# Dense adjacency built for 8 destinations per window, with bf16 weight pieces and one-hots for 8 steps at a time

## The chip, the cores and the metric

The kernel runs on one core of a Trainium2 chip. The metric is device time in microseconds (us), the median of several executions.
## The reference

A graph network over 3125 nodes of 128 features and 100000 edges sorted by destination. The source of an edge is uniform; the destination is `3125 * u**2` of a uniform `u`, so low node numbers have many more edges than high ones. The first layer is three hops of a weighted sum; attention, an isomorphism layer and three principal-aggregation layers follow, each residual and normalised.

```python
def _spmm(edge_row, edge_col, edge_vals, emb):
    msgs = edge_vals[:, None] * emb[edge_col]
    return jax.ops.segment_sum(msgs, edge_row, num_segments=N_NODES)
for _ in range(3):
    emb = _spmm(dst, src, edge_weight, emb)
    acc = acc + emb
```

The kernel turns the edge list into two dense 3200 x 3200 matrices in DRAM: `C` (how often source s feeds destination d, kept by source) and `AT` (the summed edge weight, kept by destination). `AT` serves the three hops; `C` serves all later layers.

## The kernel before

Nodes are padded to 25 tiles of 128 (`NT`, `NP` = 3200), edges to 784 tiles of 128 (`ET`). Destinations are cut into windows of `WIN` = 16 (`NWIN` = 200; `PER` = 8 to a tile of destinations). A **step** is one tile of 128 edges seen by one window: a tile that straddles a window's end is visited again by the next one, so there are 781 + 200 = 981 steps (`STEPS`).

**The tables** (`windows_and_steps`, L45 to L232, a block of its own). DVE counts edge tiles that end below each window (L173) and below each node (L178, 25 times), which gives each window's last step and the range of each node. POOL fetches 25 gathers for the nodes' ends (L153) and then three gathers for each of 8 groups of 128 steps (L159: source, destination, weight). From these DVE makes a key (destination in the window times 25 plus source tile), the source within its tile and the weight; PE transposes them and ACT copies them out, so that each step is one column of the table `steps`. Node ends (`node_ends`) and segment starts (`pens`) go to DRAM, for much later layers.

**The matrices** (`build_adjacency`, L235 to L430, the next block). For each step DVE makes four matrices in a ring of 8 slots: the one-hot of the key over 400 cells in bf16 and again in f32 (L301, L302), the one-hot of the source in bf16 and the same times the weight in f32 (L303, L304). PE multiplies the bf16 pair into one PSUM bank and the f32 pair into another (L360, L361). After each step it compares the step number with the window's end (L363, a branch on its sequencer). Where a window ends it closes both banks with a 128 x 1 matmul of zeros each (`mark`, L341), counts, tests for the end of a tile (L369), reads the next window's end into a register (L372), waits until ACT has copied an earlier window, and opens two other banks. ACT copies both banks of a window (L403). At the end of a tile PE transposes the 25 blocks of weights (L351), ACT copies them (L409), and SP stores the tile of `C` and that of `AT`.

**The first hops** (`light_hops`, `spread`, L515). SP brings a 128 x 3200 tile of `AT` at a time into a ring of 3, PE multiplies; DVE and POOL are idle until the sum is copied out (L510).

The order is fixed in the code: one list of instructions per engine and block, semaphores between engines, and a barrier at the end of each block. The branch and the registers of the window logic run on PE's own sequencer, in line with its matmuls.

Of the kernel before, what the change touches and what calls it, by code (L numbers as in the profile page):

```python
# [4 lines left out]
FP32 = mybir.dt.float32  # L5
# [7 lines left out]
P = 128  # L13
# [8 lines left out]
WIN = 16  # L22
# [3 lines left out]
STEPS = N_EDGES // P + NWIN  # L26
SG = -(-STEPS // P)
CHUNK = 400
# [16 lines left out]
def windows_and_steps(nc, io, st):  # L45

    with ExitStack() as ctx:
# [3 lines left out]
        def sem(name):  # L52
            return ctx.enter_context(nc.semaphore(name))
# [4 lines left out]
        node_p1_i = sb("node_p1_i", [P, NT], INT32)  # L58
        node_p1 = sb("node_p1", [P, NT], FP32)
        step_i = sb("step_i", [P, SG], INT32)  # L60
        step_f = sb("step_f", [P, SG], FP32)
        win_thr_i = sb("win_thr_i", [P, 2], INT32)
        win_thr = sb("win_thr", [P, 2], FP32)
        win_tile = sb("win_tile", [P, 2], FP32)
        win_end_i = sb("win_end_i", [P, 2], INT32)
        ends_bi = sb("ends_bi", [P, NWIN], INT32)
        ends_b = sb("ends_b", [P, NWIN], FP32)
        node_tile = sb("node_tile", [P, NT], FP32)
        node_tile_i = sb("node_tile_i", [P, NT], INT32)
        node_rows_i = sb("node_rows_i", [P, NT, P], INT32)  # L70
        node_rows = sb("node_rows", [P, P], FP32)
        node_cnt = sb("node_cnt", [P, NT], FP32)
        end_f = sb("end_f", [P, NT], FP32)
        win_of = sb("win_of", [P, SG], FP32)
        tile_of = sb("tile_of", [P, SG], FP32)
        tile_of_i = sb("tile_of_i", [P, SG], INT32)
        src_s = sb("src_s", [P, SG, P], INT32)
        dst_s = sb("dst_s", [P, SG, P], INT32)
        wgt_s = sb("wgt_s", [P, SG, P], FP32)
        shi_i = sb("shi_i", [P, SG, P], INT32)  # L80
        slo_i = sb("slo_i", [P, SG, P], INT32)
        key_f = sb("key_f", [P, SG, P], FP32)
        slo_f = sb("slo_f", [P, SG, P], FP32)
        tabs = (key_f, slo_f, wgt_s)
        dst_cur = sb("dst_cur", [P, EP // P], INT32)
        dst_prev = sb("dst_prev", [P, EP // P], INT32)
        differs = sb("differs", [P, EP // P], FP32)
        pens = sb("start_pens", [P, 2, EP // P], BF16)
        zero_row = sb("zero_row", [1, P], FP32)
        psT = [ctx.enter_context(nc.psum_tensor(f"psT{i}", [P, 512], FP32)) for i in range(2)]  # L90

        s_const = sem("p0_const")
        s_last = sem("p0_last")
        s_dst = sem("p0_dst")
        s_chain = sem("p0_chain")
        s_wend = sem("p0_wend")
        s_wout = sem("p0_wout")
        s_wback = sem("p0_wback")
        s_nidx = sem("p0_nidx")
        s_ngat = sem("p0_ngat")  # L100
        s_sidx = sem("p0_sidx")
        s_sgat = sem("p0_sgat")
        s_end = sem("p0_end")
        s_eout = sem("p0_eout")
        s_pen = sem("p0_pen")
        s_pout = sem("p0_pout")
        s_tabs = sem("p0_tabs")
        s_tr = sem("p0_tr")
        s_ev = sem("p0_ev")
        s_zout = sem("p0_zero_out")  # L110

        with nc.Block() as block:
            @block.sync
            def _(sp):
                sp.dma_start(last_i[:, :], io["dst_last"].to_broadcast((P, ET))).then_inc(s_last, 16)
                sp.dma_start(dst_cur[:, :], io["dst_pad"][1:EP + 1].rearrange("(p c) -> p c", p=P)).then_inc(s_dst, 16)
                sp.dma_start(dst_prev[:, :], io["dst_pad"][0:EP].rearrange("(p c) -> p c", p=P)).then_inc(s_dst, 16)

                sp.wait_ge(s_wend, 1)
                with nc.allow_non_contiguous_dma(reason="256 words"):  # L120
                    sp.dma_start(st["win_ends"][0:2 * P].rearrange("(j p) -> p j", p=P), win_end_i[:, :]).then_inc(s_wout, 16)
# [4 lines left out]
                sp.wait_ge(s_pen, 2)  # L126
                for i in range(2):
                    sp.dma_start(st["pens"][i, :].rearrange("(p c) -> p c", p=P), pens[:, i, :]).then_inc(s_pout, 16)

                sp.wait_ge(s_end, 1)  # L130
                with nc.allow_non_contiguous_dma(reason="3200 words"):
                    sp.dma_start(st["node_ends"][P:P + NP].rearrange("(g p) -> p g", p=P), end_f[:, :]).then_inc(s_eout, 16)
                sp.wait_ge(s_eout, 16)
                sp.wait_ge(s_pout, 32)
                sp.wait_ge(s_wback, 32)

            @block.gpsimd
            def _(pool):
                pool.iota(node_p1_i[:, :], pattern=[[P, NT]], base=1, channel_multiplier=1).then_inc(s_const, 1)
                pool.iota(step_i[:, :], pattern=[[P, SG]], base=0, channel_multiplier=1).then_inc(s_const, 1)  # L140
                pool.iota(win_thr_i[:, :], pattern=[[P * WIN, 2]], base=WIN, channel_multiplier=WIN).then_inc(s_const, 1)
                pool.memset(st["ident"][:, :], 0.0).then_inc(s_const, 1)
                pool.wait_ge(s_const, 4)
                pool.affine_select(out=st["ident"][:, :], in_=st["ident"][:, :], compare_op=ALU.not_equal, fill=1.0,
                                   base=0, pattern=[[-1, P]], channel_multiplier=1).then_inc(s_const, 1)
                pool.iota(st["cell_iota"][:, :], pattern=[[1, CELLS]], base=0, channel_multiplier=0,
                          allow_small_or_imprecise_dtypes=True).then_inc(s_const, 1)
                pool.memset(st["ends_row"][0:1, NWIN + 1:NWIN + 2], 0).then_inc(s_const, 1)
                pool.memset(zero_row[:, :], 0.0).then_inc(s_const, 1)

                pool.wait_ge(s_nidx, 1)
                for g in range(NT):
                    pool.indirect_dma_start(out=node_rows_i[:, g, :], out_offset=None, in_=io["dst_tiles"],  # L153
                                            in_offset=bass.IndirectOffsetOnAxis(ap=node_tile_i[:, g:g + 1], axis=0)).then_inc(s_ngat, 16)

                pool.wait_ge(s_sidx, 1)
                for g in range(SG):
                    for table, rows in ((io["src_tiles"], src_s), (io["dst_tiles"], dst_s), (io["wgt_tiles"], wgt_s)):
                        pool.indirect_dma_start(out=rows[:, g, :], out_offset=None, in_=table,  # L159
                                                in_offset=bass.IndirectOffsetOnAxis(ap=tile_of_i[:, g:g + 1], axis=0)).then_inc(s_sgat, 16)  # L160

            @block.vector
            def _(dve):
                link = Chain(dve, s_chain)
                dve.wait_ge(s_const, 7)
                link(dve.tensor_copy(node_p1[:, :], node_p1_i[:, :]))
# [4 lines left out]

                for j in range(2):
# [4 lines left out]
                for g in range(NT):  # L177
                    link(dve.tensor_scalar(junk[:, :], last_f[:, :], node_p1[:, g:g + 1], 0.0, ALU.is_lt, ALU.add,  # L178
                                           accum_out=node_tile[:, g:g + 1]))
                dve.tensor_copy(node_tile_i[:, :], node_tile[:, :]).then_inc(s_nidx, 1)  # L180
# [7 lines left out]
                dve.tensor_scalar(tile_of_i[:, :], tile_of[:, :], float(ET - 1), None, ALU.min).then_inc(s_sidx, 1)  # L188

                dve.wait_ge(s_dst, 32)  # L190
                link(dve.tensor_tensor(differs[:, :], dst_cur[:, :], dst_prev[:, :], ALU.not_equal))
                dve.tensor_scalar(pens[:, 0, :], differs[:, :], -BIG, None, ALU.mult).then_inc(s_pen, 1)
                dve.tensor_scalar(pens[:, 1, :], differs[:, :], BIG, None, ALU.mult).then_inc(s_pen, 1)

                for g in range(NT):
                    dve.wait_ge(s_ngat, 16 * NT)
                    link(dve.tensor_copy(node_rows[:, :], node_rows_i[:, g, :]))
                    link(dve.tensor_scalar(junk[:, 0:P], node_rows[:, :], node_p1[:, g:g + 1], 0.0, ALU.is_lt, ALU.add,
                                           accum_out=node_cnt[:, g:g + 1]))
                dve.scalar_tensor_tensor(end_f[:, :], node_tile[:, :], float(P), node_cnt[:, :], ALU.mult, ALU.add).then_inc(s_end, 1)  # L200

                dve.wait_ge(s_sgat, 16 * 3 * SG)
                link(dve.tensor_scalar(shi_i[:, :, :], src_s[:, :, :], 7, None, ALU.arith_shift_right))
                link(dve.tensor_scalar(slo_i[:, :, :], src_s[:, :, :], P - 1, None, ALU.bitwise_and))
                link(dve.tensor_copy(slo_f[:, :, :], slo_i[:, :, :]))
                link(dve.scalar_tensor_tensor(key_f[:, :, :], dst_s[:, :, :], float(NT), shi_i[:, :, :], ALU.mult, ALU.add))
                link(dve.tensor_scalar(win_of[:, :], win_of[:, :], -float(CELLS), None, ALU.mult))
                for g in range(SG):
                    last = dve.tensor_scalar(key_f[:, g, :], key_f[:, g, :], win_of[:, g:g + 1], None, ALU.add)
# [1782 lines left out]
```

## Time and profile before

| what | value |
|---|---|
| median of 3 runs | 6737.56 us (6731.57 to 6748.27) |
| span of the profiled execution | 6734.6 us |
| tables block | 0 to 114.8 us |
| matrices block, with its last stores | 114.8 to 1325 us |
| first hop | 1335 to 1480 us |
| busy over the span | PE 70%, DVE 61%, POOL 37%, ACT 30% |

The page gives no time of its own for the profiled execution beyond its span; the span lies 3.0 us under the median of the runs. Row 2 of the page cuts the span into slices of 168 us; the tables and matrices are the first eight.
### The profile page before, as it was taken

How to read it: one execution, taken by the hardware profiler on the slowest of the kernel's cores; microseconds unless marked ns; L12 is line 12 of the kernel's file. 1: busy time of each engine (PE TensorE's matmuls, PEld its weight loads, DVE VectorE, ACT ScalarE, POOL GpSimd, SP SyncE). 2: the span in 40 equal slices, each digit the busy share in tenths (PEclk: the TensorE clock that was granted, in tenths of full speed). 3: DMA queues.
4: the chain of work that ended last, by engine and by line, in shares of the span. 5: the costliest groups of instructions: out<-in, count | busy, mean ns of one | idle time of the engine just before them, and what ended most of it. 6: DMA issues, size and time to landing. Idle time of an engine off the chain costs nothing. (4 is left out here: it accounts for less than half of the span.)

```text
span 6734.6 us, 78542 instructions
## 1 busy us (share of the span) xinstructions
PE 4694.9 (70%) x18462; PEld 2700.1 (40%) x18463; DVE 4130.7 (61%) x8100; ACT 2050.2 (30%) x3560; POOL 2483.9 (37%) x3086
## 2 busy tenths in 40 slices
PE   3999888799720377778467777766676766776675
PEld 1455444455410122224344444444444434444443
DVE  6998877500179999990355555555555554555556
ACT  0012222200122577761233233133333323333322
POOL 2000000000000000000277777647777746777772
PEclk9999999899855799999788888888888888888887
DMA  1012222377433111106477777547778746778782
GB/s 30 19 58 71 79 84 81 130 270 276 159 117 117 63 54 58 55 23 244 134 245 247 243 246 248 177 144 247 241 248 245 247 119 199 245 245 246 246 249 70
DMA packets 673434, 1097.40 MB, mean 163 GB/s; under 512 B 70232, under 2 KB 532802, under 8 KB 650578
## 3 DMA queue, kind: packets, MB, share of 16 engines
q1 hardware_dynamic: 592928, 929.20, 40.6%
q0 software_dynamic: 80432, 167.34, 10.0%
q8 instruction: 33, 0.54, 0.0%
q14 instruction: 39, 0.32, 0.0%
q10 hardware_dynamic: 2, 0.00, 0.0%
HBM read 699.10 MB, written 397.17 MB: 163 GB/s over the span
## 5 line engine op out<-in xcount | busy, mean ns | idle before, releaser
L1338 POOL DMA_INDIRECT gathered<-P,gather_idx x2352 | 2235.4, 950 | 627.5 <-issue 573.2
L1463 DVE TENSOR_TENSOR_SCAN running<-pen_rows,running,ps 128x512 f32<-128x512 bf16 x1170 | 1434.0, 1267 | 3.6 <-issue 0.5
L1510 ACT COPY run_rows<-ps 128x512 f32<-128x512 f32 x1176 | 631.0, 588 | 2121.2 <-PE ps L1350 2104.4
L1380 PE MATMUL ps<-span_counts,powers 128*128 128x448 f32 x2100 | 1034.4, 622 | 37.4 <-DVE update L1447 13.1
L1387 PE MATMUL ps<-ident,gathered 128*128 128x128 f32 x2352 | 430.6, 313 | 838.1 <-DMA gathered<-P,gather_idx 834.9
L986 PE MATMUL ps<-gat_share,gat_message 128*32 128x400 f32 x1600 | 563.0, 507 | 562.1 <-DVE gat_message L950 561.8
L1409 DVE COPY gather_idx<-src_cols 128x4 int32 (+1 forms) x600 | 117.8, 198 | 1330.5 <-PE ps L1387 1306.8
L361 PE MATMUL ps_windows<-cells_a,rows_a 128*128 128x400 f32 x1962 | 859.3, 520 | 0.0
L906 POOL PARTITION_ALL_REDUCE gat_best_all<-gat_best_all x1 | 0.4, 377 | 2159.3 <-issue 2159.3
L1387 PEld LDWEIGHTS ps<-ident,gathered 128*128 128x128 f32 x2352 | 304.3, 159 | 1219.4 <-DMA gathered<-P,gather_idx 1023.5
L1350 PE MATMUL ps<-ident,running 128*128 128x128 f32 x4704 | 737.4, 309 | 30.1 <-DVE running L1463 29.0
L1350 PEld LDWEIGHTS ps<-ident,running 128*128 128x128 f32 x4704 | 639.3, 161 | 45.2 <-issue 34.8
L534 PE MATMUL ps<-ring,stat 128*128 128x400 f32 x1600 | 547.8, 506 | 69.8 <-DMA ring<-AT 40.6
L986 PEld LDWEIGHTS ps<-gat_share,gat_message 128*32 128x32 f32 x1600 | 169.5, 111 | 956.0 <-DVE gat_message L950 634.0
L1380 PEld LDWEIGHTS ps<-span_counts,powers 128*128 128x128 f32 x2100 | 426.7, 226 | 303.7 <-issue 264.4
L534 PEld LDWEIGHTS ps<-ring,stat 128*128 128x128 f32 x1600 | 308.7, 193 | 307.2 <-DMA ring<-AT 41.2
L301 DVE TENSOR_SCALAR cells_c<-cell_iota,step_now 128x400 bf16<-128x400 f16 x981 | 317.2, 323 | 182.3 <-PE ps_windows L361 181.3
L302 DVE TENSOR_SCALAR cells_a<-cell_iota_f,step_now 128x400 f32<-128x400 f32 x981 | 419.3, 427 | 0.0
L361 PEld LDWEIGHTS ps_windows<-cells_a,rows_a 128*128 128x128 f32 x1962 | 343.8, 194 | 162.2 <-issue 148.0
L873 DVE CUSTOM_DVE_ANT_0 gat_best_junk<-gat_a_dst,gat_pen 128x3200 bf16<-128x3200 f32 x100 | 346.7, 3488 | 52.0 <-issue 52.0
L403 ACT COPY stage_c<-ps_windows 128x400 f32<-128x400 f32 x200 | 98.4, 492 | 906.8 <-PE ps_windows L341 906.8
L1100 POOL MEMSET src_cols<- 128x16 int32 x1 | 0.1, 111 | 990.8 <-POOLq L636 990.8
(282 smaller groups left out, 5343.5 us busy)
## 6 DMA issues: line engine op xcount, KB each, us to landing
extremes<-run_rows SPq DMA_DIRECT2D x588, 512.0 KB
pen_rows<-pens SPq DMA_DIRECT2D x294, 512.0 KB
ring<-AT SPq DMA_DIRECT2D x75, 1600.0 KB, 7.5
ring<-C SPq DMA_DIRECT2D x75, 1600.0 KB, 6.7
span_counts<-C SPq DMA_DIRECT2D x525, 224.0 KB, 4.4
C<-stage_c SPq DMA_DIRECT2D x25, 1600.0 KB, 7.1
AT<-stage_t SPq DMA_DIRECT2D x25, 1600.0 KB, 6.2
gathered<-P,gather_idx POOLq DMA_INDIRECT x2352
```

The source lines that it names most:

```text
L301: dve.tensor_scalar(cells_c[:, slot, :], st["cell_iota"][:, :], col(0), None, ALU.is_equal)
L302: dve.tensor_scalar(cells_a[:, slot, :], iota_f[:, :], col(0), None, ALU.is_equal)
L361: pe.matmul(ps[:, bass.ds(at + SUMS, CELLS)], rows_a[:, slot, :], cells_a[:, slot, :], start=False, stop=False, skip_group_check=True).the ...
L534: last = pe.matmul(banks(st)[:, c, :], stat[:, slot, :], ring[:, slot, c * CHUNK:(c + 1) * CHUNK], start=isinstance(t, int) and t == 0, st ...
L873: dve.tensor_tensor_reduce(out=junk[:, h, :], in0=a_dst[:, h, :], in1=pen[:, slot, :], scale=1.0, scalar=-3e38, op0=ALU.subtract, op1=ALU. ...
L986: last = pe.matmul(banks(st)[h * HD:(h + 1) * HD, c, :], message[:, h % 2, :], share[:, h % 2, c * CHUNK:(c + 1) * CHUNK], start=isinstanc ...
L1338: pool.indirect_dma_start(out=got[:, u, q, :], out_offset=None, in_=st["P"], in_offset=bass.IndirectOffsetOnAxis(ap=idx[:, u, q:q + 1], ax ...
L1350: last = pe.transpose(ps[:, BACK + 2 * parity + i, q * P:(q + 1) * P], run[:, parity, i, q * P:(q + 1) * P], st["ident"][:, :])
L1380: last = pe.matmul(ps[:, SUM + i, 0:SPAN], powers[:, u % 2, i, :], counts[:, u, :], start=start, stop=isinstance(turn, int) and turn == TU ...
L1387: last = pe.transpose(ps[:, IN + u % 2, q * P:(q + 1) * P], got[:, u, q, :], st["ident"][:, :])
L1463: last = dve.tensor_tensor_scan(run[:, u % 2, i, :], pen[:, half, i, u % 2 * EI:(u % 2 + 1) * EI], ps[:, IN + u % 2, :], start, ALU.add, op)
L1510: act.copy(rows[:, u, :, i, :], ps[:, BACK + 2 * (u % 2) + i, :].rearrange("p (q f) -> p q f", f=FEAT)).then_inc(s_rows.sem, 1)
```

## The change

It touches the two blocks that build the matrices, and the first hop.

- A window has 8 destinations: 400 windows, 200 cells, 16 windows to a tile, and 781 + 400 steps, rounded up to 1184.
- The weighted matrix is no longer made by source and transposed. A **lane** is (destination in the window, source's block of 256), 104 lanes in all; the step's product of lanes by the one-hot in a block of 256 sources is already the layout of `AT`, and is stored as `A_blocks` (windows x 104 x 256). `AT` is a view of it with rows 3328 long, of which 3200 are loaded.
- The weight is split into three bf16 numbers whose sum is the f32 weight; there are three matmuls of 256 columns, one for each piece, in place of one f32 matmul of 400.
- `C` cells and `A` block of a window share one bank; there are four banks, three opened ahead. One `mark` closes and one opens. The next end is read one window earlier.
- DVE makes one-hots for 8 steps in one two-tensor operation. The step's number is kept twice in the table, and read in pairs (innermost dimension of two, then a step of 0). Seven operations make 8 steps.
- The tables are made in batches of 4 groups, from one gather a group (source, destination and weight in one row of 384 words). Node ends and segment starts leave this block: `mark_nodes` makes them on DVE and POOL beside the first hop, with its DMAs on POOL's queue.

```diff
-WIN = 16
+WIN = 8
-STEPS = N_EDGES // P + NWIN
+GRP = 8
+STEPS = -(-(N_EDGES // P + NWIN) // (2 * GRP)) * 2 * GRP
+PIECES = 3
+BLOCK = 256
+LANES = WIN * -(-NP // BLOCK)
...
-                    dve.tensor_scalar(cells_c[:, slot, :], st["cell_iota"][:, :], col(0), None, ALU.is_equal)
-                    dve.tensor_scalar(cells_a[:, slot, :], iota_f[:, :], col(0), None, ALU.is_equal)
-                    dve.tensor_scalar(rows_c[:, slot, :], st["cell_iota"][:, 0:P], col(1), None, ALU.is_equal)
-                    dve.tensor_scalar(rows_a[:, slot, :], iota_f[:, 0:P], col(1), col(2), ALU.is_equal, ALU.mult).then_inc(s_made, 1)
+                def of_step(table, at, n):
+                    return table[:, bass.ds(at, GRP), :].unsqueeze(2).to_broadcast((P, GRP, n // 2, 2))
+                def make(g, half):
...
+                    dve.tensor_tensor(lane, iota(LANES), of_step(st["lane2"], at, LANES), ALU.is_equal).then_inc(s_onehot, 1)
+                    dve.tensor_tensor(in_pairs(rows[:, slots, :]), iota(P), of_step(st["lo2"], at, P), ALU.is_equal)
+                    dve.tensor_tensor(in_pairs(cells[:, slots, :]), iota(CELLS), of_step(st["key2"], at, CELLS), ALU.is_equal)
+                    dve.tensor_tensor(in_pairs(blocks[:, slots, :]), iota(BLOCK), of_step(st["in_block2"], at, BLOCK), ALU.is_equal)
+                    dve.wait_ge(s_onehot, g + 1)
+                    for i in range(PIECES):
+                        last = dve.tensor_tensor(in_pairs(lanes[:, 1 + i, slots, :]), lane, of_step(st["w2"][:, i, :, :], at, LANES), ALU.mult)
+                    last.then_inc(s_made, 1)
...
+                def close_window(at):
+                    mark(at, False).then_inc(s_win, 1)
+                    pe.reg_mov(ends_at, next_end)
+                    w = pe.snap(window, min_val=0, max_val=NWIN - 1)
+                    pe.load(next_end, st["ends_row"][0:1, bass.ds(w + 3, 1)])
+                    pe.reg_add(bank, bank, 512)
+                    pe.reg_alu(bank, bank, 512 * BANKS - 1, ALU.bitwise_and)
+                    pe.reg_alu(opened, bank, 1024, ALU.bitwise_xor)
+                    pe.wait_ge(s_free, w + AHEAD)
+                    mark(pe.snap(opened, min_val=0, max_val=512 * (BANKS - 1)), True)
+                    pe.reg_add(window, window, 1)
                 def step(k, slot):
-                    pe.wait_ge(s_made, k + 1)
-                    at = pe.snap(half, min_val=0, max_val=512)
-                    pe.matmul(ps[:, bass.ds(at, CELLS)], rows_c[:, slot, :], cells_c[:, slot, :], start=False, stop=False, skip_group_check=True)
-                    pe.matmul(ps[:, bass.ds(at + SUMS, CELLS)], rows_a[:, slot, :], cells_a[:, slot, :],
-                              start=False, stop=False, skip_group_check=True).then_inc(s_used, 1)
+                    at = pe.snap(bank, min_val=0, max_val=512 * (BANKS - 1))
+                    pe.matmul(ps[:, bass.ds(at, CELLS)], rows[:, slot, :], cells[:, slot, :], start=False, stop=False, skip_group_check=True)
+                    for i in range(PIECES):
+                        last = pe.matmul(ps[0:LANES, bass.ds(at + CELLS, BLOCK)], lanes[:, 1 + i, slot, :], blocks[:, slot, :],
+                                         start=False, stop=False, skip_group_check=True)
                     with pe.If_eq(ends_at, k + 1):
...
-            spread(nc, st, st["AT"], x, et)
+        if hop == 0:
+            with ExitStack() as ctx:
+                spread(nc, st, st["AT"], x, et, mark_nodes(nc, io, st, ctx))
```

## Rows read from the trace of the kernel before

**Rows 1.** Stretches of the span: length, then busy us of each engine (instructions), granted clock, DMA.
```profile
0.00:115.00 115.00, 4.91 (x24) 3.89 (x25) 55.74 (x173) 4.94 (x9) 48.82 (x61) 1.00 0.25 43
...
115.00:287.00 172.00, 163.00 (x540) 73.82 (x541) 171.93 (x726) 7.28 (x18) 0.00 (x0) 0.99 0.00 0
287.00:912.00 625.00, 561.15 (x2347) 313.02 (x2346) 550.13 (x2299) 136.56 (x299) 0.00 (x0) 0.98 0.20 68
912.00:1313.00 401.00, 335.05 (x1461) 187.59 (x1458) 280.60 (x1148) 115.22 (x253) 0.00 (x0) 0.97 0.26 90
...
1335.00:1480.00 145.00, 137.43 (x400) 77.39 (x400) 0.13 (x1) 7.35 (x26) 0.00 (x0) 0.95 0.77 283
```

**Rows 2.** The same stretches, only L360, one matmul and one load a step.
```profile
115.00:287.00 172.00, 56.81 (x167) 16.07 (x167) 0.99 0.00 0
287.00:912.00 625.00, 182.34 (x536) 52.72 (x536) 0.98 0.20 68
912.00:1313.00 401.00, 96.25 (x278) 27.31 (x278) 0.97 0.26 90
```

**Rows 3.** Waits of DVE from 912 to 1313: total us, times, longest.
```profile
DVE cells_c L301 <- PE ps_windows L361: 106.8, 76, 7.3
```

**Rows 4.** Timeline of PE, start and us: first matmuls of windows.
```profile
1007.29 0.34 PE L360 MATMUL ps_windows<-cells_c,rows_c 128*128 128x400 bf16 x1
1007.47 0.89 PE L361 MATMUL ps_windows<-cells_a,rows_a 128*128 128x400 f32 x2
...
1011.33 0.34 PE L360 MATMUL ps_windows<-cells_c,rows_c 128*128 128x400 bf16 x1
...
1015.21 0.34 PE L360 MATMUL ps_windows<-cells_c,rows_c 128*128 128x400 bf16 x1
...
1018.66 0.34 PE L360 MATMUL ps_windows<-cells_c,rows_c 128*128 128x400 bf16 x1
```

**Rows 5.** Lines of PE's sequencer, 912 to 1313: count, ns min/median/max.
```profile
L358 PEldq ALU_OP  x239: 36/36/36, 917.3 to 1301.0; - x120
...
L359 PEldq FUSED_REGOPS  x278: 44/49/49, 917.4 to 1310.5; - x139
...
L361 PEldq FUSED_REGOPS  x278: 52/52/52, 917.6 to 1310.6; - x139
...
L363 PEldq COMPARE_BRANCH  x278: 66/207/214, 917.7 to 1310.8; - x139
...
L369 PEldq COMPARE_BRANCH  x88: 66/213/327, 920.7 to 1311.5; - x88
...
L372 PEldq TENSOR_LOAD <-ends_row x88: 297/304/962, 916.0 to 1309.8; - x88
```

**Rows 6.** The branch at the end of a much later loop.
```profile
L1307 PEldq COMPARE_BRANCH  x105: 76/207/219, 3357.6 to 6574.0; - x105
...
L1307 DVEq COMPARE_BRANCH  x105: 50/56/80, 3358.4 to 6575.1; - x105
```

**Rows 7.** Timeline of PE: four marks in a row.
```profile
1000.52 0.24 PE L341 MATMUL ps_windows<-zero_b 128*128 128x1 bf16 x4
```

**Rows 8.** Groups of DVE by line: busy us, mean ns, idle before.
```profile
L301 DVE TENSOR_SCALAR cells_c<-cell_iota,step_now 128x400 bf16<-128x400 f16 x981 | 317.2, 323 | 182.3 <-PE ps_windows L361 181.3
L303 DVE TENSOR_SCALAR rows_c<-cell_iota,step_now 128x128 bf16<-128x128 f16 x981 | 248.9, 254 | 0.0
L680 DVE TENSOR_SCALAR buf_b<-buf_b,node_cols 128x3200 f32<-128x3200 f32 x1 | 1.9, 1886 | 0.0
L962 DVE TENSOR_TENSOR gat_exp<-gat_exp,norm_work 128x3200 f32<-128x3200 f32 x50 | 174.5, 3491 | 0.0
```

**Rows 9.** The tables block: groups, then the moment the last gather has landed.
```profile
L178 DVE TENSOR_SCALAR_CACHE_REDUCE cmp_junk<-last_f,node_p 128x784 f32<-128x784 f32 x25 | 25.7, 1029 | 0.9
L153 POOL DMA_INDIRECT node_rows_i<-in_dst_tiles,node_tile_i x25 | 24.6, 983 | 39.9 <-DVE node_tile_i L180 32.6 <-issue 7.3
...
103.36 0.69 DVE L203 TENSOR_SCALAR shi_i<-src_s 128x1024 int32<-128x1024 int32 x1 [17.26 <-DMA wgt_s<-in_wgt_tiles,tile_of_i]
```

More of the change, by code:

```diff
@@ L45, in windows_and_steps @@
 def windows_and_steps(nc, io, st):
+    BATCHES = [(lo, min(lo + 4, SG)) for lo in range(0, SG, 4)]
     with ExitStack() as ctx:
@@ L84, in windows_and_steps @@
[L84 to L94, printed above, removed]
@@ new lines, in windows_and_steps @@
+        part_i = sb("src_parts", [P, 4, 4, P], INT32)
+        columns = sb("column_rows", [P, 4, SG, P], FP32)
+        rest1 = sb("weight_rest1", [P, 4 * P, 2], FP32)
+        rest2 = sb("weight_rest2", [P, 4 * P, 2], FP32)
+        psT = ctx.enter_context(nc.psum_tensor("psT", [P, 8, 512], FP32))
+        tables = [st[name] for name in ("key2", "lane2", "lo2", "in_block2")]
+        s_const, s_last, s_chain, s_wend, s_wout, s_wback = (sem(n) for n in ("const", "last", "chain", "wend", "wout", "wback"))
@@ new lines, in windows_and_steps, with cols, paired, turned @@
+        s_sidx, s_keys, s_tr, s_cols, s_split = (sem(n) for n in ("sidx", "keys", "turned", "columns_out", "pieces_out"))
+        s_sgat = [sem(f"edges_in{g}") for g in range(SG)]
+        def cols(b):
+            lo, hi = BATCHES[b]
+            return lo * P, hi * P
+        def paired(buf, b):
+            lo, hi = cols(b)
+            return buf[:, lo:hi, :]
+        def turned(b, i):
+            lo, hi = cols(b)
+            return psT[:, (5 * b + i) % 8, 0:hi - lo].unsqueeze(2).to_broadcast((P, hi - lo, 2))
@@ L147, in _ @@
                           allow_small_or_imprecise_dtypes=True).then_inc(s_const, 1)
[L148 to L154, printed above, removed]
+                pool.memset(st["ends_row"][0:1, NWIN + 1:NWIN + 4], 0).then_inc(s_const, 1)
@@ L212, in _ @@
+                keys(0)
+                for b in range(1, len(BATCHES)):
+                    keys(b)
+                    split(b - 1)
+                split(len(BATCHES) - 1)
             @block.tensor
             def _(pe):
-                pe.wait_ge(s_const, 5)
-                pe.wait_ge(s_tabs, 1)
-                for n in range(3 * SG // 4):
-                    if n >= 2:
-                        pe.wait_ge(s_ev, n - 1)
-                    for q in range(4):
-                        i, g = divmod(4 * n + q, SG)
-                        last = pe.transpose(psT[n % 2][:, q * P:(q + 1) * P], tabs[i][:, g, :], st["ident"][:, :])
-                    last.then_inc(s_tr, 1)
+                pe.wait_ge(s_const, 4)
@@ new lines, in _ @@
+                for b in range(len(BATCHES)):
+                    lo, hi = BATCHES[b]
+                    pe.wait_ge(s_keys, b + 1)
+                    for i in range(5):
+                        n = 5 * b + i
+                        if n >= 8:
+                            before, which = divmod(n - 8, 5)
+                            if which < 4:
+                                pe.wait_ge(s_cols, 4 * before + which + 1)
+                            else:
+                                pe.wait_ge(s_split, before + 1)
+                        for q, g in enumerate(range(lo, hi)):
+                            row = columns[:, i, g, :] if i < 4 else edges[:, g, 2, :].bitcast(FP32)
+                            last = pe.transpose(psT[:, n % 8, q * P:(q + 1) * P], row, st["ident"][:, :])
+                        last.then_inc(s_tr, 1)
@@ L306, in work @@
-                def work(turn, slots, first=False):
-                    for slot in range(slots):
-                        if slot % HALF == 0:
-                            dve.wait_ge(s_now, 2 * turn + slot // HALF + 1)
-                        if not first:
-                            dve.wait_ge(s_used, (turn - 1) * RING + slot + 1)
-                        make(slot)
-                        if slot == 0:
-                            if not first:
-                                dve.wait_ge(s_made, turn * RING)
-                            columns(turn, 1)
-                        elif slot == HALF and slots == RING:
-                            dve.wait_ge(s_made, turn * RING + HALF)
-                            columns(turn + 1, 0)
@@ L324, in _, with iota @@
-                columns(0, 0)
-                work(0, RING, True)
-                with dve.Fori(1, STEPS // RING) as turn:
-                    work(turn, RING)
-                work(STEPS // RING, STEPS % RING)
+                def iota(n):
+                    return st["cell_iota"][:, 0:n].rearrange("p (a b) -> p a b", b=2).unsqueeze(1).to_broadcast((P, GRP, n // 2, 2))
+                def of_step(table, at, n):
+                    return table[:, bass.ds(at, GRP), :].unsqueeze(2).to_broadcast((P, GRP, n // 2, 2))
@@ L330, in _ @@
+                make(0, 0)
+                make(1, 1)
+                with dve.Fori(1, STEPS // SLOTS) as turn:
+                    for half in range(2):
+                        dve.wait_ge(s_used, turn * 2 + half - 1)
+                        make(turn * 2 + half, half)
             @block.tensor
             def _(pe):
-                half = pe.alloc_register("window_half")
+                bank = pe.alloc_register("window_bank")
+                opened = pe.alloc_register("opened_bank")
@@ L333, in _ @@
                 window = pe.alloc_register("window")
-                left = pe.alloc_register("windows_left_in_tile")
-                tile_no = pe.alloc_register("tile_no")
                 ends_at = pe.alloc_register("window_ends_at")
+                next_end = pe.alloc_register("next_window_ends_at")
                 def mark(at, start):
-                    for off in (0, SUMS):
-                        last = pe.matmul(ps[:, bass.ds(at + (off + CELLS), 1)], zero_b[:, :], zero_b[:, 0:1], start=start, stop=not start, skip_group_check=True)
-                    return last
@@ L344, in transposes @@
-                def transposes():
-                    t = pe.snap(tile_no)
-                    pe.wait_ge(s_free, (t + 1) * PER * 2 + AHEAD)
-                    for b in range(TB):
-                        pe.wait_ge(s_trc, t * TB + b + 1)
-                        for q in range(min(4, NT - 4 * b)):
-                            last = pe.transpose(ps_t[b % 2][:, q * P:(q + 1) * P], stage_a[:, 4 * b + q, :], st["ident"][:, :])
-                        last.then_inc(s_tr, 1)
-                    pe.reg_add(tile_no, tile_no, 1)
-                    pe.reg_mov(left, PER)
@@ L356, in step @@
-                def step(k, slot):
-                    pe.wait_ge(s_made, k + 1)
-                    at = pe.snap(half, min_val=0, max_val=512)
-                    pe.matmul(ps[:, bass.ds(at, CELLS)], rows_c[:, slot, :], cells_c[:, slot, :], start=False, stop=False, skip_group_check=True)
-                    pe.matmul(ps[:, bass.ds(at + SUMS, CELLS)], rows_a[:, slot, :], cells_a[:, slot, :],
-                              start=False, stop=False, skip_group_check=True).then_inc(s_used, 1)
-                    with pe.If_eq(ends_at, k + 1):
-                        mark(at, False).then_inc(s_win, 1)
-                        pe.reg_add(window, window, 1)
-                        pe.reg_alu(half, half, 512, ALU.bitwise_xor)
-                        pe.reg_add(left, left, -1)
-                        with pe.If_eq(left, 0):
-                            transposes()
-                        w = pe.snap(window, min_val=1, max_val=NWIN)
-                        pe.load(ends_at, st["ends_row"][0:1, bass.ds(w + 1, 1)])
-                        pe.wait_ge(s_free, w * 2)
-                        mark(pe.snap(half, min_val=0, max_val=512), True)
+                    return pe.matmul(ps[:, bass.ds(at + MARK, 1)], zero_b[:, :], zero_b[:, 0:1], start=start, stop=not start, skip_group_check=True)
@@ L376, in _ @@
                 pe.wait_ge(s_zero, 1)
-                pe.reg_mov(half, 0)
+                pe.reg_mov(bank, 0)
                 pe.reg_mov(window, 0)
-                pe.reg_mov(left, PER)
-                pe.reg_mov(tile_no, 0)
                 pe.load(ends_at, st["ends_row"][0:1, 1:2])
-                mark(pe.snap(half, min_val=0, max_val=512), True)
-                with pe.Fori(0, STEPS // RING) as turn:
-                    for slot in range(RING):
-                        step(turn * RING + slot, slot)
@@ L386, in _ @@
-                for k in range(STEPS // RING * RING, STEPS):
-                    step(k, k % RING)
+                pe.load(next_end, st["ends_row"][0:1, 2:3])
+                for i in range(BANKS - 1):
+                    mark(i * 512, True)
+                with pe.Fori(0, STEPS // SLOTS) as turn:
+                    for slot in range(SLOTS):
+                        if slot % GRP == 0:
+                            pe.wait_ge(s_made, turn * 2 + slot // GRP + 1)
+                        step(turn * SLOTS + slot, slot)
@@ L411, in _ @@
-                tile(0, 0, True)
-                tile(1, 1, True)
+                        act.wait_ge(s_win, t * PER + j + 1)
+                        if j == 0 and stored is not None:
+                            act.wait_ge(s_cout[parity], stored)
+                            act.wait_ge(s_aout[parity], stored)
+                        at = j % BANKS * 512
+                        act.copy(stage_c[:, parity, :, j * WIN:(j + 1) * WIN], ps[:, at:at + CELLS].rearrange("p (d s) -> p s d", s=NT))
@@ L427, in _ @@
-                over_tiles(sp, tile)
+                    sp.dma_start(st["A_blocks"][bass.ds(t * PER, PER), :, :].rearrange("w l b -> l w b"), stage_a[:, parity, :, :]).then_inc(s_aout[parity], 16)
+                with sp.Fori(0, NT // 2) as half:
+                    store(half * 2, 0)
+                    store(half * 2 + 1, 1)
+                store(NT - 1, 0)
                 for i in range(2):
                     sp.wait_ge(s_cout[i], 16 * ((NT + 1 - i) // 2))
-                    sp.wait_ge(s_tout[i], 16 * ((NT + 1 - i) // 2))
+                    sp.wait_ge(s_aout[i], 16 * ((NT + 1 - i) // 2))
@@ L490, in dyn_tile, with empty_banks @@
     return buf[0:rows, bass.ds(t * width, width)]
-def empty_banks(nc, block, st, out, ready, count):
+def empty_banks(nc, block, st, out, ready, count, beside=None):
     sig = st["sig"]
@@ L507, in _ @@
     def _(dve):
+        if beside:
+            beside(dve)
         if count:
@@ L512, in empty_banks, with spread @@
     return scalar
-def spread(nc, st, matrix, xn, out):
+def spread(nc, st, matrix, xn, out, beside=None):
     sig, ring, stat = st["sig"], st["ring"], st["stat"]
@@ L537, in _ @@
             in_ring(pe, RING, multiply)
-        empty = empty_banks(nc, block, st, out, used, NT)
+        if beside:
+            @block.gpsimd
+            def _(pool):
+                beside[0](pool)
+        empty = empty_banks(nc, block, st, out, used, NT, beside and beside[1])
         @block.scalar
```

322 lines of the change are left out of this document (160 added, 162 removed).

## The prediction
> **What bounds the kernel now.** I read the stretches first. The two blocks that change end at 1325 of 6734.6 us; the layers behind them are not edited, so every term is sought in this part. The tables take 115 us, with DVE busy for 56 and POOL for 49 of them [rows 1]: a chain with waits, not a full engine. The matrices follow in three stretches. Row counts of L360 give the steps: 167 in the first 172 us, 536 in the next 625, 278 in the last 401 [rows 2]. That is 1.03, 1.17 and 1.44 us a step, although each step has the same work. In the first stretch DVE is busy for 171.93 of 172 us: DVE bounds it, at 1.03 us a step [rows 1]. In the last DVE waits 106.8 us, for PE to give back slots [rows 3]. PE it is, then, but not PE's array: what grows is not the step but the share of windows (8, 104 and 88 of them, so 21, 5 and 3 steps a window).
>
> The timeline shows it. The window that begins at 1007.29 has 4 steps and lasts 4.04 us; the one at 1015.21 has 3 and lasts 3.45 [rows 4]. The difference is one step, 0.59 us (I take 0.60), which is less than the array needs for it, and what is left, 3.45 - 3 x 0.60 = 1.65 us, is the price of closing a window. The window at 1011.33 also has 3 steps but holds the end of a turn of the loop: 3.88 us, so that edge costs 0.43. This is the pace of PE's instruction sequencer. Each step issues an ALU_OP (36 ns), two FUSED_REGOPS (49 and 52) and a COMPARE_BRANCH (207, or 66 where the window ends) [rows 5]: 344 ns busy, the other 0.26 us is issue between them. Closing reads a register from memory (304 ns), has a second branch (213) and some nine short operations [rows 5]. So the sparse two thirds of the build are bound by issue, and there more windows cost more.
>
> **The change part by part.**
>
> *One step on PE.* The new step has the same four sequencer operations: the step number, the bank's address, the address behind the cells, the branch. The three weight matmuls share one address; that an expression used twice is computed once is seen in the step number, which the wait on L358 computes and the branch on L363 uses with no ALU_OP of its own [rows 5]. Two load-and-matmul pairs are added. Four marks in a row take 0.24 us, of which one alone is 0.17, so a pair adds 0.025 us of issue [rows 7]. New step: 0.60 + 2 x 0.025 = 0.65 us. Were each address computed again, it would be 0.2 us more (two operations of 0.1). The array has 200 + 3 x 256 = 968 columns to stream; L360 streams 400 in 0.18 us (the next matmul starts at 1007.47 [rows 4]), so 0.44 us a step: beside the issue, not on top of it. At half the granted clock, 1.2 GHz, it is 0.87, still hidden where windows are short (1.74 us for two steps against a window of 2.55) and about level with the issue in the first stretch.
>
> *Closing a window.* Removed: the tile test with its branch (0.213), one of the mark's address operations at each end, the counter. Added: a register move, two bank operations, one count. By durations of the same kinds [rows 5] the listed operations fall from about 0.95 to 0.70 us, and one operation fewer issues at some 0.08. I take 1.25 us in place of 1.65, with 1.15 and 1.50 as ends. The register load stays: read a window early, it still holds the sequencer for its 304 ns.
>
> *The loop of PE.* Steps are the old count plus one for each added window: 175, 640 and 366 (and 3 of padding); windows 16, 208 and 176. Turns of 16 steps cost 0.43 each, waits on a group of 8 one short operation (0.1).
> - First stretch: 175 x 0.65 + 16 x 1.25 + 7 = 141 us, before 172.
> - Second: 640 x 0.65 + 208 x 1.25 + 25 = 701, before 625.
> - Third: 366 x 0.65 + 176 x 1.25 + 15 = 473, before 401.
>
> Together 1315 against 1198: +117 us. The old loop's sum by the same prices, 981 x 0.60 + 200 x 1.65 + 53, is 972 plus 25 ends of tiles, so the old kernel hides part of its issue behind DVE's 1.03 us; the new one hides nothing and has twice the windows.
>
> *DVE.* Eight steps are 8 x (104 + 128 + 200 + 256 + 3 x 104) = 8000 elements in seven operations. The trace has no two-tensor operation on 16-bit data. In f32 one takes 3491 ns for 3200, 1.09 ns an element; one-tensor operations run at 0.25 ns in 16 bit ((323 - 254) / 272 between L301 and L303) and at up to 0.59 in f32 [rows 8]. Ends: 0.52 ns by that ratio, 1.09 without it. I take 0.52, since all operands are 16 bit: 4.2 + 7 x 0.1 = 4.9 us, 0.61 a step, just under PE's 0.65 and far under it where windows close. So DVE is hidden everywhere; at 1.09 it is 1.18 a step and bounds the first two stretches.
>
> *ACT* is busy 115 us for the last 88 windows [rows 1], 1.3 us each, for 800 columns and the transposes; with 200 + 256 columns and none it stays well under a window's 2.55. Hidden.
>
> *The tables.* Leaving: 25 counts of 1.03 and 25 gathers at 1.27 us with their issue, on the path to the table gathers [rows 9]; 24 table gathers become 10. Index ready near 31 us (two more counts, ten longer reductions, a second trip of 512 words through DRAM) in place of a POOL queue that is free at 35 + 32 = 67; ten gathers and landing to 47, where before the last lands at 103.36 [rows 9]. The arithmetic behind it grows: some 7 us of keys and 5 of splitting for a batch of 4 groups, on DVE in a row, two and a half batches, the first from 39: it ends near 71 (60 to 80). Gain 114.8 - 71 = 43 us.
>
> *Beside the first hop* DVE and POOL are free for 145 us [rows 1]. `mark_nodes` is 26 us of counts, 32 of gathers, some 17 of second counts (25 pairs of short operations under 0.7 us), loads and a store of 3200 single words: about 105. Hidden, with +3 us for DMAs it shares; the cost if it outlasts the hop is up to 20. The first group of 8 starts the loop 3 us later and the last tile's transposes give 3 back: 0.
>
> **Sum.** 6734.6 + 117 - 43 + 3 = 6811.6, against the span of the execution; with the 3.0 us by which the runs' median lies above it, 6815 us, 1.2% slower.
>
> A rule of the Trainium skill speaks for less. Its page "Advanced Engine Details and Errata", section Control Flow Timing, gives about 108 ns for a compare-and-branch. The rows have 207 for one that jumps on PE and 66 for one that falls through; by the page's figure, as an estimate, the 784 jumps would cost 0.1 us less each.
>
> **The rivals.**
>
> *A, faster: the jump gets cheap.* The branch of a step now jumps over some 20 instructions, not over a hundred with transposes inlined. If a short jump costs PE what falling through does (66 and not 207 ns), 784 x 0.141 = 110 us go: 6705. For it: DVE's branch takes 56 [rows 6]. Against: PE's takes 207 at the end of quite another loop as well [rows 6], so distance doesn't seem to matter. It turns the sign once a jump costs under 110 ns. Chance 0.12, and 0.05 for a jump at half of 207 ns, which saves 784 x 0.10 = 78 us and ends at 6737, no change.
>
> *B, faster: issue isn't the limit.* If the sequencer's operations ran beside the array, DVE's 0.61 us would set 1184 x 0.61 + 15 = 737: 6237 us. For it: within a long window steps follow at the array's pace. Against: 3 and 4 steps differ by less than the array's time for one [rows 4]. Chance 0.06.
>
> *C, slower: DVE at 1.09 ns.* 1.18 us a step makes 207 and 755 of the first two stretches, +120: 6935. For it: pairs repeated with a step of 0 are an odd pattern, and no row shows one. Against: the ratio in rows 8. The page "VectorE: DVE Perf Modes", section on the perf-mode tiers, gives a two-tensor operation twice the f32 rate in 16 bit; no run here shows that yet. Chance 0.11.
>
> *D, slower: each matmul computes its address.* 1184 x 0.2 = +237: 7052. The single ALU_OP speaks against it. Chance 0.04.
>
> **How the numbers follow.** The forecast holds 0.62, mostly between 6760 and 6880 (closing 1.15 to 1.50, tables 60 to 80, step 0.62 to 0.70). Changes within 0.3%, about 20 us, can't be told from none. Faster: B, most of A: 0.15. Same: the half price, the rest of A and the forecast's low end: 0.11. Slower: 0.74. The range runs from A to C, 6705 to 6935; B, D and the tails are left out.
>
> **What would show it.** PE's step in a window of many steps at 0.65 us with COMPARE_BRANCH still at 207 ns; a window of two steps at 2.55; no FUSED_REGOPS beyond two a step; DVE idle a quarter to half of the time, waiting for PE; its seven operations together 4.9 us for 8 steps; the matrices starting near 71 us; first hop unchanged near 145. A branch near 70 ns, or a loop below 1200 us, makes it wrong.

## The result and the profile after

The changed kernel takes 6837.82 us (median of 4 runs, 6833.27 to 6841.58), against 6737.91 for the kernel before beside it: ratio 1.0144, 95% interval 1.0129 to 1.0158. It is slower, by 100 us where 78 were forecast. Two later kernels turned out to be the same program (below); their medians, 6826.74 and 6831.26, are 92 and 96 us above the 6735.17 of the kernel before beside them. The profiled execution spans 6838.0 us.

Block by block, between the barriers of the two traces: tables 114.0 to 69.5 (-44.6), matrices 1210.5 to 1339.8 (+129.3), first hop 147.0 to 155.7 (+8.7), everything behind it +10.0; together +103.4. The last item is scatter: in the trace of one of the repeats the part behind the first hop takes 5248.6 us, 4 less than before.

The stretches of the trace after, as in [rows 1]: length, busy us of PE, PEld, DVE, ACT and POOL, granted clock, DMA share, GB/s.

```profile
0.00:70.00 70.00, 11.42 (x50) 10.26 (x51) 42.40 (x99) 10.86 (x13) 11.01 (x20) 1.00 0.12 37
70.00:210.00 140.00, 115.22 (x734) 71.60 (x734) 108.84 (x162) 9.79 (x33) 0.00 (x0) 0.99 0.00 0
210.00:910.00 700.00, 531.30 (x2976) 388.47 (x2976) 378.92 (x560) 124.46 (x416) 0.00 (x0) 0.71 0.24 62
910.00:1395.00 485.00, 352.77 (x1829) 262.76 (x1829) 213.13 (x315) 105.91 (x354) 0.00 (x0) 0.57 0.30 77
1419.00:1575.00 156.00, 140.10 (x400) 78.31 (x400) 45.51 (x133) 8.74 (x26) 29.50 (x34) 0.93 0.81 284
```

The cuts lie where step 175 and step 815 begin, so the three middle rows are the prediction's stretches of 175, 640 and 366 steps (with 3 of padding); L310, the count matmul, runs 175, 640 and 369 times in them.

140, 700 and 485 us were forecast as 141, 701 and 473. DVE, full in the first stretch before, has slack in all three. PE's sequencer in the last stretch, as in [rows 5] (count, ns min/median/max, first and last start):

```profile
L309 PEldq FUSED_REGOPS  x369: 44/44/50, 910.1 to 1393.7; - x185
...
L312 PEldq FUSED_REGOPS  x369: 46/52/52, 910.3 to 1393.8; - x185
...
L316 PEldq COMPARE_BRANCH  x369: 66/207/208, 910.5 to 1394.0; - x185
L316 PEldq ALU_OP  x346: 32/32/36, 910.4 to 1393.9; - x173
...
L299 PEldq TENSOR_LOAD <-ends_row x176: 298/303/1440, 912.6 to 1391.4; - x176
```

The same four operations a step as before. Median distances from one start to the next: L309 to L312 128 ns, L312 to the ALU_OP of L316 130, that to the branch 96, a taken branch to the next step 265: 0.62 us a step. A window of two steps with a fast load and no loop edge, on PE's timeline (start and us):

```profile
1028.53 0.34 PE L310 MATMUL ps_windows<-cells,rows 128*128 128x200 bf16 x1
...
1029.33 0.37 PE L310 MATMUL ps_windows<-cells,rows 128*128 128x200 bf16 x1
...
1030.89 0.34 PE L310 MATMUL ps_windows<-cells,rows 128*128 128x200 bf16 x1
```

2.36 us, where 2.55 were forecast; less two steps of 0.62, closing costs 1.12.

DVE, two groups of the build (busy us, mean ns, idle before):

```profile
L269 DVE TENSOR_TENSOR blocks<-cell_iota,step_in_block 128x2048 bf16<-128x2048 f16 x148 | 180.3, 1218 | 0.0
...
L266 DVE TENSOR_TENSOR lanes<-cell_iota,step_lane 128x832 bf16<-128x832 f16 x148 | 87.6, 592 | 604.0 <-PE ps_windows L312 604.0
```

DVE waits for PE for 604 us. The two groups give its rate: (1218 - 592) / (2048 - 832) = 0.51 ns an element.

### The profile page after: what moved, and what is told of

It is laid out like the page before. It is cut to its first block and busy times, and to the rows that moved or that the text cites. A ratio compares the mean times of both kernels' runs of the same rounds, so it can differ in the third digit from the quotient of the medians.

```text
span 6838.0 us, 79655 instructions
## 1 busy us (share of the span) xinstructions
PE 4637.8 (68%) x19657; PEld 2858.5 (42%) x19658; DVE 3861.2 (56%) x5025; ACT 2034.4 (30%) x3790; POOL 2482.7 (36%) x3079
## 5 line engine op out<-in xcount | busy, mean ns | idle before, releaser
L1399 PE MATMUL ps<-span_counts,powers 128*128 128x448 f32 x2100 | 1019.4, 614 | 38.2 <-DVE update L1466 13.0
L312 PE MATMUL ps_windows<-blocks,lanes 128*104 128x256 bf16 x3552 | 827.6, 363 | 0.9
L312 PEld LDWEIGHTS ps_windows<-blocks,lanes 128*104 128x104 bf16 x3552 | 500.3, 169 | 57.5 <-issue 4.4
L343 ACT COPY stage_c<-ps_windows 128x200 f32<-128x200 f32 x400 | 130.5, 326 | 1082.1 <-PE ps_windows L293 1082.1
L266 DVE TENSOR_TENSOR lanes<-cell_iota,step_lane 128x832 bf16<-128x832 f16 x148 | 87.6, 592 | 604.0 <-PE ps_windows L312 604.0
L310 PE MATMUL ps_windows<-cells,rows 128*128 128x200 bf16 x1184 | 375.7, 317 | 49.8 <-issue 25.6
```

Source lines behind the costliest of these rows:

```text
L310: pe.matmul(ps[:, bass.ds(at, CELLS)], rows[:, slot, :], cells[:, slot, :], start=False, stop=False, skip_group_check=True)
L312: last = pe.matmul(ps[0:LANES, bass.ds(at + CELLS, BLOCK)], lanes[:, 1 + i, slot, :], blocks[:, slot, :], start=False, stop=False, skip_gr ...
L343: act.copy(stage_c[:, parity, :, j * WIN:(j + 1) * WIN], ps[:, at:at + CELLS].rearrange("p (d s) -> p s d", s=NT))
L1399: last = pe.matmul(ps[:, SUM + i, 0:SPAN], powers[:, u % 2, i, :], counts[:, u, :], start=start, stop=isinstance(turn, int) and turn == TU ...
```

## Experiments

Theory: PE's sequencer issues one instruction after another through the whole build, and the doubled number of windows (with 203 more steps) is the loss. Rivals: the array (its clock fell to 0.57), ScalarE's copies, DVE's one-hots. The groups by line spoke for ScalarE: L293, the opening mark, has idle time put down to its copies:

```profile
L293 PE MATMUL ps_windows<-zero_b 128*128 128x1 bf16 x803 | 150.5, 188 | 281.1 <-ACT stage_a L344 206.0 <-issue 72.0
```

**Less array work.**
```diff
-                    for i in range(PIECES):
+                    for i in range(1):
```

> Leaves out two of the three matmuls of the weighted matrix in every step (one piece of the weight instead of three); everything else, VectorE's work too, stays. If TensorE's issue sets the build's time and a further weights-load and matmul pair costs the queue nothing (L312 to L316 took 130 ns with three pairs): 6838 us, within 10. By the 0.025 us per pair that the prediction took: 1184 steps x 2 x 0.025 = 59 us less, 6779. If the array is what the build waits for, 512 of 968 columns go, 0.21 us a step at 2.4 GHz and 0.43 at 1.2: 250 to 500 us less, 6340 to 6590. If ScalarE's copies or VectorE's one-hots set it: 6838.

6826.49 us (6823.68 to 6829.4), as the two repeats of the changed kernel. The stretches, same columns:

```profile
69.00:209.00 140.00, 106.26 (x385) 49.81 (x385) 109.03 (x163) 9.79 (x33) 0.00 (x0) 0.50 0.00 0
209.00:905.00 696.00, 430.16 (x1691) 212.11 (x1691) 378.92 (x560) 124.18 (x414) 0.00 (x0) 0.50 0.24 62
905.00:1390.00 485.00, 266.23 (x1097) 135.30 (x1097) 213.17 (x315) 106.18 (x354) 0.00 (x0) 0.50 0.30 76
```

With half of the weight loads and matmuls gone, 140, 696 and 485 us again, now at 1.2 GHz throughout (0.50). So neither the array nor its clock sets the pace from step 175 on. In the first stretch the lower clock makes up for the lesser work (PE is busy for 106 us, before 115), so the array is not tested there; the extra branch below tests it. A further pair costs the queue nothing that shows: the matrices are 4 us shorter for 2368 pairs fewer, and L312 to L316 still takes 130 ns.

**More issue, first attempt.** One register addition a step, and one register load a closing:
```diff
+                    pe.reg_add(spent, spent, 1)
...
+                    pe.load(spent, st["ends_row"][0:1, bass.ds(w + 3, 1)])
```

> One more register addition on TensorE in every step, nothing else. If the issue sets the time everywhere in the build: 1184 x 0.097 us = 115 us more, 6953. If it sets it only in a part, less by that part. If the array, ScalarE or VectorE sets it: 6838, within 10.

> One more register load on TensorE at every closing of a window (400 of them), of the same word. If the issue sets the time: 400 x 0.36 us (the median of a load) = 144 us more, 6982; with the mean of 0.56 us, 224 more, 7062. If the array, ScalarE or VectorE sets it: 6838, within 10.

6826.74 and 6831.26 us. They say nothing on the theory: neither trace has the added instructions. The compiler left them out, most likely because the register is never read; the load of the second attempt, whose register is read, stays. They served as repeats, so further gains are counted from 6830.

**More issue, second attempt.**
```diff
+                    with pe.If_eq(next_end, 100000):
+                        mark(at, False)
                     with pe.If_eq(ends_at, k + 1):
```

> One more compare-and-branch on TensorE in every step, on a condition that never holds (so it is taken past the one matmul in it). If the issue sets the time in the whole build: 1184 steps x 0.265 us (pitch of a taken branch) = 314 us more than the 6830 of the changed kernel, 7144. If the issue sets it only in the thinner part of the list (some half of the steps): 150 more, 6980. If the array, ScalarE's copies or VectorE's one-hots set it: 6830, within 10.

```diff
+                    pe.load(spent, st["ends_row"][0:1, bass.ds(w + 2, 1)])
...
+                with pe.If_eq(spent, 0):
+                    mark(0, False)
```

> One more register load in every closing of a window, of another word, into a register that is read behind the loop, so that the instruction stays in the program; with it comes one address calculation. If the issue sets the time: 400 x (0.123 + 0.36) = 193 us more than 6830, 7023; with slow loads in the mean (0.56) 273 more, 7103. If the array, ScalarE or VectorE sets it: 6830, within 10.

7149.14 us (7143.97 to 7161.23) and 7054.94 us (7051.18 to 7055.96): +319 and +225. PE's sequencer has 1184 more branches in the first of the two:

```profile
L316 PEldq COMPARE_BRANCH  x1184: 200/200/328, 74.2 to 1705.3; - x198
```

And 400 more loads in the second:

```profile
L301 PEldq TENSOR_LOAD <-ends_row x400: 296/298/1385, 101.9 to 1614.2; - x134
```

The stretches with the extra branch, cut at the same steps:

```profile
69.00:255.00 186.00, 138.29 (x734) 81.87 (x734) 108.80 (x162) 9.19 (x31) 0.00 (x0) 0.80 0.00 0
255.00:1123.00 868.00, 634.01 (x2977) 393.44 (x2976) 378.79 (x560) 124.87 (x417) 0.00 (x0) 0.54 0.20 50
1123.00:1706.00 583.00, 388.99 (x1829) 243.94 (x1829) 213.07 (x315) 106.09 (x354) 0.00 (x0) 0.50 0.25 64
```

The matrices grow by 312 us, 0.264 for each branch, the whole distance between two starts, and by 0.26 to 0.27 a step in each of the three stretches (46, 168 and 98 us): no part of it fell beside a wait. With the extra load they grow by 223 us, 0.56 a closing. That is the load in full too: the 193 us of the expectation's fast load, and 35 more, since the slow loads take 114 us over the fast ones in its trace and 79 without the extra load; 228 in all. So ScalarE's name on the idle time of L293 is only that of the last semaphore event; had PE waited for its copies, part of the extra load, which stands just ahead of that mark, would have been hidden there.

**Sixteen destinations again, the rest of the change kept.** Blocks of 400 make 16 x 8 = 128 lanes; counts and weights get a bank each.
```diff
-WIN = 8
+WIN = 16
-BLOCK = 256
+BLOCK = 400
...
+                    for column in (CELLS, BANK + BLOCK):
+                        last = pe.matmul(ps[:, bass.ds(at + column, 1)], zero_b[:, :], zero_b[:, 0:1], start=start, stop=not start, skip_group_check=True)
```

> Everything of the change but the eight destinations: 16 destinations to a window again, rows of the weighted matrix in blocks of 400, so that 16 x 8 lanes fill the partitions; counts and weights have a bank each, and each bank its own mark. If the issue sets the time: 992 steps x 0.62 + 200 closings x 1.45 (1.2 and two more marks of 0.13) + 62 turns x 0.43 + 124 group waits x 0.1 = 944 us, with some 20 for VectorE in the dense part and 25 for slow loads 990 against 1320: 6505 us (6460 to 6570). If the array sets it: 1600 columns a step, 0.67 us at 2.4 GHz (hidden) but 1.33 us at 1.2 GHz, 1320 us or more: 6840 to 7000. If VectorE takes 1.09 ns per element and not 0.52: 12.5 us for eight steps, some 1500 us: 7000. If the number of windows is nothing to the loss (only the form of the step is): 6838 less 192 steps x 0.62 = 6720.

> The kernel with 16 destinations to a window and blocks of 400, with the block number of an edge rounded as it should be (one more VectorE operation for each of two batches in the tables, some 1 us): 6478 us, within 10, by the theory that the issue sets the time; none of the rivals says other than before.

> The same with one mark at the closing of a window and not two (the two at the opening stay). If the issue sets the time: 200 x 0.124 us = 25 us less than with two, 6454. If not: no difference from x_win16b, within 10.

6477.53 us; in this first form the block number came out one too high in the upper half of a block, so those edges are missing from the weighted matrix; the amount of work is the same. With the number rounded down: 6481.16 us (6478.16 to 6484.78), ratio to before 0.962, interval 0.9604 to 0.9636. With one closing mark: 6462.36 (6457.06 to 6469.09), 0.9595, interval 0.9579 to 0.9611: the two intervals overlap, but the medians lie 19 us apart and the matrices 17.6, where 25 were expected. In the trace of the last one DVE is busy for 178 of the 184 us from 66 to 250, so it sets the pace there, and part of the marks is probably hidden behind it. The stretch of its matrices:

```profile
58.00:1042.00 984.00, 781.38 (x4574) 431.69 (x4574) 812.77 (x870) 177.53 (x401) 0.00 (x0) 0.99 0.26 83
```

The whole loss hangs on the eight destinations. From x_win16b to the changed kernel the matrices grow by 339 us. 192 more steps at 0.62 are 119, and 200 more closings at 1.35 (the mean, worked out below) are 270; x_win16b has two further marks in each of its 200 closings, 50 us at the expected price and 35 at the measured one. The sum is 339 to 354; it leaves out the stretch where DVE sets the pace of x_win16b, and no run separates the steps from the closings. Everything else in the change is a gain, 255 us against the kernel before with the same 200 windows. The array streams 1600 columns a step here, against 968, and is busy for 781 of 984 us, at a granted clock of 0.99.

**The moved node ends alone**, put into the kernel before (one line of the edit; the others move the code that it calls):
```diff
+                spread(nc, st, st["AT"], x, et, mark_nodes(nc, io, st, ctx))
```

> The kernel before with one part of the change alone: node ends and segment starts are worked out beside the first hop and not in the tables' block; windows of 16, one-hots, weights and transposes as before. By the prediction's terms: tables 43 us less, first hop 3 more: 6735 - 40 = 6695. By the trace of the changed kernel the hop pays 9: 6701. If the moved work is only paid elsewhere: 6735.

6707.22 us (6696.29 to 6708.0), ratio 0.9952, interval 0.9936 to 0.9969: 34 us less. In its trace the tables are 46.5 us shorter and the hop 9.0 longer. DMA totals of the first hop in the kernel before:

```profile
DMA packets 3601, 40.98 MB, mean 279 GB/s; under 512 B 400, under 2 KB 400, under 8 KB 400
```

And with the moved work:

```profile
DMA packets 4883, 44.25 MB, mean 284 GB/s; under 512 B 992, under 2 KB 992, under 8 KB 1680
```

The hop moves at the same rate and carries 3.27 MB more, 11.5 us at 284 GB/s. That fits the 9.0, and the tiles of the matrix land in 8.8 us after their issue and not in 7.7 (medians); but no run changed the bytes alone.

**The slow register loads.** Of 402 loads in the changed kernel 102 take 0.6 to 1.5 us. Of the 110 loads during which packets of a DMA are under way 102 take over 0.45 us, of the other 292 one does. The kernel before has such slow loads too: 45 of 200, 26 us more in all. Two groups of L299, from 930 to 957 us, where no store is under way, and from 957 to 975, where one tile's are:

```profile
L299 PEldq TENSOR_LOAD <-ends_row x10: 299/302/308, 931.5 to 956.0; - x10
...
L299 PEldq TENSOR_LOAD <-ends_row x5: 783/973/1384, 958.3 to 971.7; - x5
```
```diff
+                    sp.dma_start(st["A_copy"][bass.ds(t * PER, PER), :, :].rearrange("w l b -> l w b"), stage_a[:, parity, :, :]).then_inc(s_aout[parity], 16)
```

> The weighted blocks of every tile are stored a second time, to memory that nothing reads, behind their first store on the same queue; no instruction of TensorE, VectorE or ScalarE changes. In the trace of the changed kernel 102 of 402 register loads on TensorE take 0.8 to 1.5 us and not 0.30, 79 us more in all, and those looked at fall together with the stores of a tile (some 14 of 33 us). If the stores slow the loads and the issue sets the time: 7 us more of stores a tile, 2.5 windows of 1.3 to 1.5 more slow loads, so 25 x 2.5 x 0.77 = 48 us and 7 for the last store: 6885 (6860 to 6900). If the slow loads have another cause, or the issue isn't what the build waits for: only the last store, 6837.

6886.94 us (6883.49 to 6888.79). 153 loads are slow in place of 102, and the matrices are 55.5 us longer; the excess of the slow loads over 0.303 us goes from 79 to 125 us, which is 46 of them. The other 9 pass behind the last matmul, with the last store.

## Why the prediction was right, point by point

- **What bounds the build.** Right: issue, in all three stretches. The extra branch and the extra load were paid in full.
- **A step**, put at 0.65: 0.62. The two further pairs, sized at 0.025 each from marks in a row [rows 7], are free, since they lie inside the 130 ns that the sequencer spends there anyway, with one pair or three. 1184 x 0.03 = 36 us too much.
- **A closing**, put at 1.25: some 1.14 with a fast load (1.12 in the window shown; 1.15 as the rest of the loop's 1319 us), at the low end of 1.15 to 1.50. But I took 304 ns for every load; the maximum of 962 stood in the same row [rows 5] and I passed it over. The slow quarter adds 79 us, 0.20 a closing: 1.35 in the mean, 40 us too little.
- **The loop**: 1315 forecast, 1319 from the first count matmul to the last. The errors of the step and of the closing cancel; that is luck, and the match of the stretches is better than the terms deserve. (Of the 140 us of the first stretch 5 pass before the first matmul.) Against the loop before, 1194 by the same measure and not 1198, it is +125.
- **The ends of the block**, put at 0: +4. The loop starts 3 us later, as said, but the last tile gave nothing back: from the last step to the barrier 15.9 us, before 14.6.
- **The tables**, 71 us: 70.2. Right.
- **The first hop**, +3: +9. The work is hidden on DVE and POOL, as said; that the hop pays in shared DMA fits the bytes and is not shown by itself. The size was a guess without a row: 3.27 MB over the hop's own rate would have given 11.
- **DVE**, 4.9 us for eight steps: 4.61 from one first operation to the next (70.33 to 74.94 us). The 0.52 ns taken for 16-bit data holds, 0.51 and not 1.09. But it does not follow from the ratio that was named: 0.25 to 0.59 [rows 8] makes 0.46 of 1.09, and 0.52 is nearer to a half of it. With 0.46 DVE would have been hidden just as well. The Trainium skill's page "VectorE: DVE Perf Modes", section The perf-mode tier table, has two-tensor operations in 16 bit at twice the f32 rate; this trace agrees, pairs with a step of 0 included.
- **Rival A** falls: the branch over some 20 instructions takes 207 ns as before. **B** falls with the extra branch. **C** falls with DVE's rate. **D** falls: two FUSED_REGOPS a step.
- **The sum**: +77 forecast, +103 between the two spans. Of the 26 us between them 10 are the scatter behind the hop, 8 the loop (4 of them the old loop, taken 4 too long), 6 the hop and 4 the ends, less 2 for the tables.

The Trainium skill's page "Advanced Engine Details and Errata", section Control Flow Timing, gives about 108 ns for a compare-and-branch. On PE's sequencer a taken one takes 200 to 207 here and adds 264 to the time of a loop that it bounds; the measurement decides.

## What to carry to other kernels

Where a sequencer's issue bounds a loop, count its instructions and how often each group of them runs, not the columns or the clock: two of three weight matmuls taken out here changed nothing, and halving the number of windows gave some 350 us. A change of several parts can hide a good kernel: undo the parts one at a time. To add work as a probe, look in the trace for the instruction before reading the time.

## What the hardware showed that was not expected

- Register loads on PE slow from 0.30 us to between 0.6 and 1.5 while stores of a tile are under way, and since they hold the sequencer, stores that nothing waits for cost 79 us here. In the kernel before the slow loads add up to 26.
- The granted clock, a mean of the two levels 1.2 and 2.4 GHz, fell to 0.57, with PE busy for 73% of that stretch, and to 0.50 with less work; in the kernel with 1600 columns a step it stayed at 0.99. The build took the same time at 0.99, 0.71 and 0.57 (140, 700 and 485 us) as at 0.50 with half of the matmuls (140, 696 and 485).
